# The first norm's squares, split into high and low parts for two fp32r mean products

### Which function is being tuned?

```python
def _layernorm(x, axis=-1, eps=1e-05):
    m = jnp.mean(x, axis=axis, keepdims=True)
    v = jnp.var(x, axis=axis, keepdims=True)
    return (x - m) / jnp.sqrt(v + eps)

h = _L0_tok_ref(x, W, b, cls_token, pos_emb)   # patches (64, 143, 768) @ W.T + b, cls row, + pos: (64, 144, 128)
h = h + _L0_attn_ref(_layernorm(h, axis=-1), ...)
h = h + _L0_ffn_ref(_layernorm(h, axis=-1), ...)
```

### What was edited?

ScalarE squares the centred values twice, once into an fp32 tile and once into an fp32r tile (the high part). GpSimd subtracts the second from the first (the low part), between its low tokens and its product. TensorE takes the mean with two fp32r products that add up in PSUM, where one fp32 product stood. The constant matrix is copied to fp32r by ScalarE once, ahead of the loop.

```diff
                 def squares(n):
                     act.wait_ge(centred, n + 1)
+                    after(act, sq_split, n - 1)
+                    act.activation(sq[:, n % 2, :], cen_ps[:, n % CEN, 0:LT], ACT.Square)
                     after(act, var_ready, n - 1)
-                    act.activation(sq[:, n % 2, :], cen_ps[:, n % CEN, 0:LT], ACT.Square).then_inc(squared, 1)
+                    act.activation(sq_hi[:, n % 2, :], cen_ps[:, n % CEN, 0:LT], ACT.Square).then_inc(squared, 1)
...
                 act.wait_ge(attn_in, 48)
+                act.wait_ge(consts, 1)
+                act.activation(mean_r[:, :], mean_all[:, :], ACT.Copy)
                 act.activation(centre[:, :], centre_raw[:, :], ACT.Copy)
                 act.activation(half_centre[:, :], centre_raw[:, :], ACT.Copy, scale=-0.5).then_inc(centre_ready, 1)
-                act.wait_ge(consts, 1)
...
+                def low_squares(n):
+                    pool.wait_ge(squared, n + 1)
+                    after(pool, var_ready, n - 1)
+                    pool.tensor_tensor(sq_lo[:, n % 2, :], sq[:, n % 2, :], sq_hi[:, n % 2, :].bitcast(F32),
+                                       ALU.subtract).then_inc(sq_split, 1)
...
                 for n in range(LOADS + 3):
                     if 1 <= n <= LOADS:
                         low_tokens(n - 1)
+                    if 2 <= n <= LOADS + 1:
+                        low_squares(n - 2)
                     if n >= 3:
                         products(n - 3)
...
                 def variance(n):
-                    pe.wait_ge(squared, n + 1)
+                    pe.wait_ge(sq_split, n + 1)
                     after(pe, ratio_ready, n - 1)
-                    pe.matmul(var_ps[:, n % 2, 0:LT], mean_all[:, :], sq[:, n % 2, :],
-                              start=True, stop=True).then_inc(var_ready, 1)
+                    pe.matmul(var_ps[:, n % 2, 0:LT], mean_r[:, :], sq_hi[:, n % 2, :], start=True, stop=False)
+                    pe.matmul(var_ps[:, n % 2, 0:LT], mean_r[:, :], sq_lo[:, n % 2, :],
+                              start=False, stop=True).then_inc(var_ready, 1)
```

More of the change, by code:

```diff
@@ L283, in tower @@
             sq = sb2("sq", [D, 2, LT])
+            sq_hi = sb2("sq_hi", [D, 2, LT], F32R)
+            sq_lo = sb2("sq_lo", [D, 2, LT], F32R)
+            mean_r = sb2("mean_r", [D, D], F32R)
             log_var = sb2("log_var", [D, 2, LT])
@@ L312, in tower @@
             squared = sem("squared")
+            sq_split = sem("sq_split")
             var_ready = sem("var_ready")
```

### What does the profiler show before the change?

One profiled execution on the slowest core, in us unless ns is written; L12 is line 12 of the kernel. 1 busy time (PEld: TensorE's weight loads), 2 busy tenths in 40 slices (PEclk: granted clock), 3 DMA queues, 4 the chain that ended last, 5 costly groups with the idle time before them and its releaser, 6 DMA issues. The chain is left out here.

```text
span 997.3 us, 24517 instructions
## 1 busy us (share of the span) xinstructions
PE 922.3 (92%) x6928; PEld 837.3 (84%) x6928; DVE 681.0 (68%) x2493; ACT 647.7 (65%) x2228; POOL 650.7 (65%) x660
## 2 busy tenths in 40 slices
PE   5999979999999999999969965999998999999997
PEld 4777859999999999999959824898998988989897
DVE  2565557777777777777744486778676777777756
ACT  1334348999989999989945342576665666656655
POOL 1444448778887778887755265677685776767655
PEclk9999989999999999999978965999999999999999
DMA  9667513343333344333311002232332333332322
GB/s 338 235 212 243 192 53 111 120 132 129 109 110 110 117 131 132 110 109 109 109 62 73 1 13 77 99 125 101 130 127 77 121 126 108 138 111 103 123 101 93
DMA packets 30634, 120.21 MB, mean 121 GB/s; under 512 B 3578, under 2 KB 15098, under 8 KB 26106
## 3 DMA queue, kind: packets, MB, share of 16 engines
q1 hardware_dynamic: 28440, 113.05, 33.0%
q10 hardware_dynamic: 2018, 5.13, 1.4%
HBM read 112.56 MB, written 5.60 MB: 118 GB/s over the span
## 5 line engine op out<-in xcount | busy, mean ns | idle before, releaser
L1336 POOL TENSOR_TENSOR hidden_lo<-hidden,hidden_hi 128x384 fp32r<-128x384 f32 x216 | 239.0, 1107 | 114.4 <-ACT hidden_hi L1447 112.6
L856 ACT ACTIVATE probs<-probs,neg_max 128x144 f32<-128x144 f32 x576 | 230.8, 405 | 2.5 <-DVE neg_max L948 2.3
L1505 DVE TENSOR_TENSOR silu<-silu,gates 128x384 f32<-128x384 f32 x192 | 127.9, 666 | 89.0 <-ACT silu L1433 55.2
L1433 ACT ACTIVATE silu<-g_ps 128x384 f32<-128x384 f32 x216 | 105.3, 488 | 82.1 <-PE g_ps L1375 81.2
L1447 ACT ACTIVATE hidden_hi<-hidden 128x384 fp32r<-128x384 f32 x216 | 113.3, 525 | 62.2 <-DVE hidden L1476 54.1
L762 PEld LDWEIGHTS attn_ps<-k_sb,y 128*128 128x128 f32 x1024 | 137.4, 192 | 7.2 <-issue 0.4
L762 PE MATMUL attn_ps<-k_sb,y 128*128 128x144 f32 x1024 | 142.8, 288 | 0.0
L698 POOL TENSOR_TENSOR probs<-probs,inv_sum 128x1152 f32<-128x1152 f32 x64 | 135.2, 2112 | 0.0
L948 DVE CUSTOM_DVE_ANT_0 probs<-attn_ps,bias 128x144 f32<-128x144 f32 x512 | 126.8, 299 | 11.7 <-PE attn_ps L762 10.8
L1476 DVE TENSOR_TENSOR hidden<-silu,u_ps 128x384 f32<-128x384 f32 x216 | 119.5, 553 | 14.3 <-PE u_ps L1375 2.6
L856 ACT ACTIVATION_READ_ACCUMULATOR probs<-probs,neg_max 128x1 f32 x576 | 110.1, 191 | 0.0
(11 more groups left out here) (196 smaller groups left out, 2144.3 us busy)
## 6 DMA issues: line engine op xcount, KB each, us to landing
bias<-cb_dram SPq DMA_DIRECT2D x32, 1152.0 KB
gates<-gates_dram SPq DMA_DIRECT2D x48, 768.0 KB, 4.1
patches<-xp SPq DMA_DIRECT2D x32, 858.0 KB, 4.5
bias_rest<-cb_dram SPq DMA_DIRECT2D x64, 72.0 KB
out<-resid ACTq DMA_DIRECT2D x6, 768.0 KB, 3.9
gu_raw<-egu_t SPq DMA_DIRECT2D x1, 2176.0 KB, 8.0
down_raw<-ed_t SPq DMA_DIRECT2D x1, 1088.0 KB, 10.2
cb_dram<-cb_sb SPq DMA_DIRECT2D x64, 4.5 KB
```

The costliest lines, as they stand in the source:

```text
L856: a = act.activation(probs[:, par, m, t, :], probs[:, par, m, t, :], ACT.Exp, bias=neg_max[:, par, m, t:t + 1], scale=-1.0, accum_out=row_ ...
L1336: pool.tensor_tensor(hidden_lo[:, s, :], hidden[:, s % 2, :], hidden_hi[:, s, :].bitcast(F32), ALU.subtract).then_inc(hidden_split, 1)
L1505: dve.tensor_tensor(silu[:, s % 2, :], silu[:, s % 2, :], gates[:, bass.ds(b + s * XC, XC)], ALU.mult).then_inc(gates_free if last else ga ...
```

### How fast was the old version?

| | before |
|---|---|
| time, median of 3 runs | 1001.84 us (1000.23 to 1002.61) |
| the profiled execution: its time, its span | 999.09 us, 997.3 us |
| TensorE busy, whole span | 92% |
| TensorE busy in 25 to 50, 50 to 75, 75 to 100 and 100 to 125 us | 25.00, 24.04, 25.00, 25.00 us |
| granted TensorE clock in these four stretches, and in 125 to 150 us | 1.00 in each, 0.86 |
| DMA share in these four stretches | 0.70, 0.62, 0.73, 0.56 |
| ScalarE, one Square of 288 columns (L356) | 410 ns |
| last MATMULs of the mean product, start | 133.55 us |
| first MATMUL of the attention stage behind the barrier, start | 139.84 us |

### Faster or slower?

New time over old: 1.0027, so close to no change.

The changed kernel takes 1003.52 us, the median of 14 runs (1000.52 to 1008.74). The kernel before, measured beside it, takes 1001.77 us (14 runs, 1000.16 to 1003.46). The ratio is 1.0027, with a 95% interval from 1.0016 to 1.0037: between 1.6 and 3.7 us slower.

A forecast was written before the change was run, and what follows sets the result against it. TensorE bounds the first stage at 3.65 us a step; the limit would move to the VectorE-GpSimd loop at about 3.71. Loop 1.9, drain 1.0 and copy 0.3 us sum to 3.2 us more: 1005.0 us, range 998.5 to 1008.5.

The forecast's parts named there:

- TensorE's gain: First stage: two fp32r products take about 0.28 us, not 0.48; TensorE's step falls 0.20 us to 3.45, alone 6.4 us less.
- The loop: First stage, VectorE and GpSimd: the subtraction lengthens it from 2.89 to about 3.71 us a step, costing 1.9 us.
- The drain: Behind the last step: a Square (0.41 us) and subtraction (0.79) more, product 0.20 less: 1.0 us longer, before the barrier.
- The copy of the mean matrix: Before the steady stretch of the first stage: counted as 0.3 us more.
- The strongest way to the other side: First stage: GpSimd instructions overlap or the loop has slack, TensorE stays the limit: 996.7 us; faster was given 0.15.

The follow-up runs named there:

- the second trace: The changed kernel run again with no edit, for a second trace: 1005.95 us (10 runs), ratio 1.0031 to the kernel before.
- the five altered kernels: Changed kernel with low squares behind product (1024.53 us), fp32 product restored (1004.51), low squares omitted (994.91), low squares first (995.32), low squares omitted plus unread subtraction (999.10).

### Why was the prediction right, and where its terms were off?

**The outcome and its main cause.** The kernel got 1.75 us slower (1003.52 against 1001.77 us, 1.6 to 3.7 us by the interval). The first stage got 1.78 us longer. TensorE's own step fell from 3.65 to 3.42 us, as the early steps show, but the new GpSimd subtraction, which makes the low part of the squares, stands between the low tokens and the product of the refinement, and VectorE does not start the next tokens before the refinement is done. This loop takes 3.61 us and became the limit: it took nearly all of the gain in the steady stretch, and it cost more than the gain where one-off work makes it longer and at the end of the stage. With the subtraction moved to the front of GpSimd's iteration, and nothing else altered, the step was 3.42 us, the stage 5.75 us shorter than in the changed kernel, and the time 995.3 us, where before took 1002.4 us on the same chip. And with the low squares left out, a GpSimd subtraction that nobody waits for, put in the same place of the loop, was enough to make the stage 3.21 us longer.

**The prediction's course.** It said that TensorE would gain 0.20 us a step, that the loop of VectorE and GpSimd would take over as the limit, that the drain behind the last step would grow, and that the sum would be 1005.0 us (998.5 to 1008.5). The limit moved as said, the time rose, by 1.75 us in place of 3.2, and lies in the range. But the way to the sum was in part luck: the steady stretch, which was to bring most of the loss, became shorter, and a loss in the middle of the stage, which was not in the sum, took its place. The terms:

- *TensorE's gain, said 0.20 us a step.* It is 0.22 us (3.423 against 3.646 as means of 14 steps; 0.48 us for the fp32 product, 0.26 us for the two fp32r ones). With the squares' low part left out, which keeps TensorE's two products and removes the cost, the kernel was 6.2 us faster; the prediction had worked out 6.4.
- *The loop, said 3.71 us a step, 0.06 above before.* This term was mis-sized: the loop is 3.61 us, 0.04 below before. I had put GpSimd's instructions end to end with 0.79 us each and 0.03 us between. Behind one another they start 0.75 us apart, though each row shows 0.80 us. So 32 x 0.06 = +1.9 us was wrong in sign for the steady stretch, whose last 14 steps became 0.53 us shorter.
- *The one-off work in the middle.* It was not in the sum. The prediction called TensorE busy without a gap from 25 to 125 us, but from 50 to 75 us it was busy for 24.04 us of 25, and this loss lies there. While GpSimd and VectorE make operands for the attention stage, between centring 10 and 16, the loop was already the limit in places before (4.02 us from one low-token instruction to the next), and there the subtraction costs in full (4.77 us). This part is 1.75 us longer. Against it, the first ten steps are 0.85 us shorter, since the loop needs some steps until it holds TensorE up.
- *The drain, said +1.0 us.* From centring 30 to the attention stage it is 1.41 us more (in the second trace 1.63 us). Of this 1.03 us lies ahead of the last centring: the last iteration has no projection, so TensorE waits for the last low tokens, which come at the loop's pace: 2.31 us, where it waited 1.25 us. Only 0.38 us lies behind it. The prediction had put a Square and a subtraction of the last step there, on the path to the barrier. They aren't on it: in the trace ScalarE has finished the last step's exp at 137.45 us, and VectorE comes to that step only at 138.18 us, from the refinement of the step before.
- *The copy of the mean matrix, said 0.3 us.* It is 0 us on the path. The copy starts at 6.58 us and ScalarE's next one at 6.79, so it holds ScalarE for 0.21 us; TensorE starts its first projection at 9.48 us, when the first patches' DMA has landed, and ScalarE then waits until 17.81 us for something to square.

Together: -0.85 + 1.75 - 0.53 + 1.41 = 1.78 us for the stage. The medians of the times differ by 1.75 us; that close an agreement is partly luck, as what stays open shows.

**The strongest way to the other side** named overlapping GpSimd instructions, with 996.7 us. They do overlap, by 0.05 us each, but the loop stays above TensorE's 3.42 us, so that way was not taken. 996.7 us is close to what the kernel does once the subtraction is out of the loop (995.3 us, with 1002.4 us for before on that chip).

**What stays open.** Run again, the changed kernel took 1005.95 us against 1001.08, 4.9 us more where its stage was 2.0 us longer. Its 24 runs lie between 1000.5 and 1008.7 us, the 42 of before between 999.6 and 1003.5. In its two traces the part behind the first stage is 8.8 and 7.8 us longer than before's; 5.0 us of it lie in the centring of the second norm (44.8 us from its first product to its last, where before took 39.8 and the five altered kernels 39.7 to 40.0), at another granted clock (0.61, 0.67 and 0.87 in the first trace and 0.65, 0.67 and 0.83 in the second, in the three stretches from 520 to 550 us, where before had 0.50, 0.83 and 1.00). Both traced executions were the longest of their sets, 5.2 and 2.6 us above the medians, and the traced one of before was 2.7 us below its median, so they don't stand for the usual one. But the longer executions are common: 11 of the 24 took over 1005 us, each with a mean granted clock of 0.953 to 0.956, and the other 13 had 0.956 to 0.960. None of the 42 of before took over 1003.5 us. The kernel with the subtraction that nobody waits for has two such groups as well (four runs of 994.1 to 997.7 us at 0.959 to 0.960, six of 998.9 to 1000.6 us at 0.956 to 0.957), so what it shows rests on its stage, not on its median. Whether the change itself makes such executions more frequent, by when its stages begin, was not isolated. So the first stage's 1.8 us is explained, and what is above it in the second set of runs is not. For four of the seven compared times the stage's difference gives the time's to 0.3 us; the other three are off by 1.9 us (subtraction behind the product), 2.9 us (the changed kernel run again) and -3.1 us (subtraction first), and why was not shown.

**In-order queues and the passes of fp32.** On its page "TensorE: Matmul & The Clock Gate", section "Architectural detail: the array is 16× 32×32, not 1× 128×128", the Trainium skill says that the queues of ScalarE, VectorE and (on each of its cores) GpSimd are strictly first in, first out, and that TensorE's queue can pull weight loads forward. The traces agree with the first: the same GpSimd instructions in three orders gave steps of 3.61, 4.08 and 3.42 us. On the page "FP8 and Floating Point Precision", section "TensorE Precision Notes", the Trainium skill says that true fp32 takes four passes. The times fit it: 0.48 us for one fp32 product of 288 columns and 0.13 us for one in fp32r, 3.7 times as long. The rows show two MATMUL instructions for the fp32 product, so the passes themselves are not seen.

### What carries over to other kernels?

Before giving an engine "idle" work, write down the loops through the program orders: which instruction of the next step can't start before the last of this one, on which engine, and what stands between. In the steady stretch the new instruction cost nothing outside such a loop (a step of 3.42 us), and inside it made the loop longer by its full start-to-start time, 0.75 us. If it must go on that engine, try its place in the order first: between the low tokens and the product the stage took 123.6 us, behind the product 143.4 us, and in front of both 117.8 us. And look at the stretches with one-off work and at the drain, where a hidden loop is not hidden.

### What did the runs show of the hardware that was not expected?

- GpSimd instructions of 128x288 behind one another start 0.75 to 0.76 us apart, while each row shows 0.79 to 0.80 us. A subtraction whose two operands are the same columns starts its successor after 0.63 us.
- A TensorE row that says 25.00 us busy of 25 doesn't prove that TensorE sets the pace. Each MATMUL's 0.29 us reaches over the start of the next, which follows after 0.13 us where nothing waits, so it covers a wait of up to 0.16 us. From 100 to 125 us the changed kernel's TensorE has that row, and still loses 3.61 - 3.42 = 0.19 us a step.
- A wait in front of an fp32r product showed up twice. In the steady stretch the first one starts 0.07 us late (0.20 us behind its forerunner, not 0.13), and the second follows after 0.24 us, not 0.13: 0.18 us together, nearly all of the 0.19 us a step that are lost. The weight load (0.19 us) of the first starts only 0.01 us ahead of its product there (112.76 and 112.77), and it starts 0.13 us ahead (101.29 and 101.42) in the kernel with the subtraction moved to the front, where TensorE doesn't wait.
